# The last pass of a graph kernel: ScalarE copies both blocks of a pair in one step, and the row groups get four buffers

**Profiler page.** One profiled execution on the slowest core, in us unless ns is written; L12 is line 12 of the kernel. 1 busy time (PEld: TensorE's weight loads), 2 busy tenths in 40 slices (PEclk: granted clock), 3 DMA queues, 4 the chain that ended last, 5 costly groups with the idle time before them and its releaser, 6 DMA issues.

```text
span 2329.7 us, 55205 instructions
## 1 busy us (share of the span) xinstructions
PE 2030.8 (87%) x15614; PEld 1746.8 (75%) x15614; DVE 1652.4 (71%) x4033; ACT 1509.9 (65%) x2564; POOL 1618.8 (69%) x1702
## 2 busy tenths in 40 slices
PE   2799999999999998899999899999898599989985
PEld 2677777777777776777777777777777488888884
DVE  2877777777777774677677777777774767677675
ACT  0688787787777784587887878887886422222223
POOL 3577777777777775577777777777777366677662
PEclk8899999999999999899999999999999799999998
DMA  5333333333333333433333333333333111111111
GB/s 136 91 105 104 105 103 102 104 104 104 104 104 104 104 104 92 122 102 105 104 104 104 105 104 104 104 104 105 104 105 92 54 49 51 47 50 49 47 48 45
DMA packets 153926, 214.16 MB, mean 92 GB/s; under 512 B 72836, under 2 KB 106490, under 8 KB 153711
## 3 DMA queue, kind: packets, MB, share of 16 engines
q0 software_dynamic: 54032, 110.68, 17.6%
q1 hardware_dynamic: 92638, 98.41, 15.0%
q10 hardware_dynamic: 7168, 4.09, 0.8%
HBM read 202.89 MB, written 10.12 MB: 91 GB/s over the span
## 4 chain that ended last, share of the span: by engine, by line
POOL 38%; PE 25%; issue 23%; DVE 5%; ACT 3%; DMA 3%; POOLq 1%; DVEq 1%; SPq 0%; ACTq 0%
POOL gat L568 38%; PE ps L789 7%; PE ps L798 7%; PE ps L716 5%; DVE shot L1380 2%; PE ps L637 2%; PE ps L630 1%; PE ps L643 1%; DMA gat<-dst_row 1%; DMA gat<-p_dram,idx 1%; ACT away L998 1%; DMA cbase_dram<-cint 0%; DVE msg L1400 0%; PE ps L690 0%; ACT msg L1028 0%
## 5 line engine op out<-in xcount | busy, mean ns | idle before, releaser
L568 POOL DMA_INDIRECT gat<-p_dram,idx x1352 | 1290.5, 954 | 452.9 <-issue 410.2
L1380 DVE TENSOR_SCALAR shot<-ps,row_id 128x512 fp32r<-128x512 f16 x1254 | 851.0, 743 | 207.2 <-PE ps L716 123.6
L716 PE MATMUL ps<-shot,p_hi 128*128 128x512 f32 x1650 | 681.7, 413 | 3.0 <-issue 1.8
L716 PE MATMUL ps<-shot,p_lo 128*128 128x512 f32 x1650 | 661.6, 401 | 0.0
L568 POOL DMA_INDIRECT gat<-z_dram,idx x328 | 314.3, 958 | 167.8 <-issue 107.6
L630 PEld LDWEIGHTS ps<-rhs,lhs 96*128 96x128 f32 x3232 | 404.4, 193 | 35.0 <-ACT lhs L974 18.6
L630 PE MATMUL ps<-rhs,lhs 96*128 96x128 f32 x3232 | 413.2, 278 | 17.5 <-ACT lhs L974 17.5
L716 PEld LDWEIGHTS ps<-shot,p_hi 128*128 128x128 f32 x1650 | 320.9, 195 | 94.9 <-issue 30.5
L716 PEld LDWEIGHTS ps<-shot,p_lo 128*128 128x128 f32 x1650 | 320.9, 194 | 63.9
L998 ACT ACTIVATE away<-ids_row,row_neg 128x512 f32<-128x512 f16 x396 | 284.1, 717 | 21.7 <-PE ps L716 3.4
L1400 DVE TENSOR_TENSOR msg<-ps,gat 128x512 f32<-128x512 f32 (+2 forms) x404 | 229.7, 596 | 78.6 <-DMA gat<-p_dram,idx 43.9
(11 more groups left out here) (167 smaller groups left out, 2258.2 us busy)
## 6 DMA issues: line engine op xcount, KB each, us to landing
dbc<-dst_row SPq DMA_DIRECT2D x202, 256.0 KB
lhs<-eaT SPq DMA_DIRECT2D x202, 128.0 KB
gat<-p_dram,idx POOLq DMA_INDIRECT x1352
rhs<-q_dram SPq DMA_DIRECT2D x202, 32.0 KB
gat<-z_dram,idx POOLq DMA_INDIRECT x328
idx<-src_g SPq DMA_DIRECT2D x243, 4.0 KB
p_dram<-node_a ACTq DMA_DIRECT2D x12, 256.0 KB
q_dram<-node_b SPq DMA_DIRECT2D x12, 256.0 KB, 3.3
```

Source lines behind the costliest of these rows:

```text
L568: return pool.indirect_dma_start(out=out_, out_offset=None, in_=table, in_offset=bass.IndirectOffsetOnAxis(ap=index, axis=0))
L716: mm = nc.tensor.matmul(ps_own, table[:, t, :], shot_tile(k, t), start=(t == 0 and table is p_hi), stop=(t == HI - 1 and table is p_lo))
L1380: last = V.tensor_scalar(shot_tile(k, t), ps_ids, row_id[:, t:t + 1], None, ALU.is_equal)
```

**Starting point.**

| | before |
|---|---|
| median of three runs | 2332.76 us (2329.33 to 2332.82) |
| the profiled execution | 2331.31 us, span 2329.7 us |
| TensorE busy, 2050 to 2100 us | 44.78 of 50 us |
| VectorE, ScalarE, GpSimd busy there | 38.40, 15.02, 35.46 us |
| granted TensorE clock there | 0.97 |

**Task.**

```python
# x (3125,128); 103125 edges (src, dst) sorted by dst, with attributes (103125,32) and weights
h = x
for _ in range(2):                                        # passes 1 and 2
    e = concatenate([h[src], h[dst], edge_attr], -1)
    h = h + segment_sum(relu(e @ We1 + be1) @ We2 + be2, dst)
x = layernorm(x + h + bias0)
# the last pass: a graph convolution with symmetric norm
deg = segment_sum(w, dst); dinv = where(deg > 0, rsqrt(deg), 0)
out = segment_sum((x @ W1.T)[src] * (dinv[src] * w * dinv[dst])[:, None], dst) + bias1
return layernorm(x + relu(out) + x)
```

**Modification.** In the last pass ScalarE copies block 0, then the sums of the pair before, then block 1, all in the pair's own E step; before, block 1 was copied in the next E step, ahead of that step's block 0. The P groups get four row buffers instead of two (the two old ones and the two message buffers of the passes before), four index tiles, four weighted one-hot tiles and four placement tiles. The unweighted one-hot goes to one tile of its own. The waits are counted over four buffers. The instructions and their number per step stay the same.

```diff
@@ -23,6 +23,7 @@
 HI = -(-NODES // P)
 MID = HI * P // 2
 CYCLE = 6
+Z_SLOTS = 4
 OWN_FROM = 2
 BATCHES = (NG - OWN_FROM) // 3
 OWN_LAST = NG - 1
...
@@ -164,8 +165,9 @@
         gat = [sb(f"gat{s}", [P, CH, P]) for s in range(2)]
         msg = [sb(f"msg{s}", [P, CH, MW]) for s in range(2)]
         hot = sb("hot", [P, 4 * CH * LANES])
-        spot = [sb(f"spot{s}", [P, 2, W]) for s in range(2)]
+        spot = [sb(f"spot{s}", [P, 2, W]) for s in range(Z_SLOTS)]
         kept = sb("kept", [P, 2, MW])
+        zidx = [sb(f"zidx{s}", [P, CH], i32) for s in range(Z_SLOTS)]
         idxd = sb("idxd", [P, CH], i32)
         gatq = sb("gatq", [P, CH, P])
         own_ids = sb("own_ids", [P, 2, NG], f16)
...
@@ -177,6 +179,7 @@
         ids_row = sb("ids_row", [P, 4 * P], f16)
 
         flat = [hT, xTs]
+        z_rows = [gat[0][:, :, :], gat[1][:, :, :], msg[0][:, :, 0:P], msg[1][:, :, 0:P]]
 
 
         blocks = [adj[:, :, :], node_a[:, 0:HI, :]]
...
@@ -188,8 +191,9 @@
         picked = xTs_flat[:, 3 * NG * CH:4 * NG * CH]
         dgrp = gat[0][0:NG, :, :].bitcast(i32)
         dreal = gat[1][0:NG, :, :]
-        lane_hot = [[hot[:, (2 * s + j) * CH * LANES:(2 * s + j + 1) * CH * LANES].rearrange("p (c w) -> p c w", c=CH)
-                     for j in range(2)] for s in range(2)]
+        lane_hot = [hot[:, s * CH * LANES:(s + 1) * CH * LANES].rearrange("p (c w) -> p c w", c=CH) for s in range(2)]
+        z_hot = [hot[:, s * CH * LANES:(s + 1) * CH * LANES].rearrange("p (c w) -> p c w", c=CH) for s in range(Z_SLOTS)]
+        z_raw = away[:, 0:CH * LANES].rearrange("p (c w) -> p c w", c=CH)
         wide_hot = [hot[:, j * CH * W:(j + 1) * CH * W].rearrange("p (c w) -> p c w", c=CH) for j in range(2)]
 
         ps = ctx.enter_context(nc.psum_tensor("ps", [P, 8, 512], f32))
...
@@ -495,16 +493,17 @@
                     def load3(i, at, g, n):
                         if TURN[at] == "E":
                             return
-                        slot = TURN[:at].count("P") % 2
-                        sp.wait_ge(rows_in[slot][1], rows_of3(1, i, at, back=1))
-                        sp.dma_start(idx[slot][:, :], src_g[bass.ds(g, 1), :, :].rearrange("a p k -> (a p) k")
-                                     ).then_inc(idx_in[slot], 16)
+                        slot = TURN[:at].count("P") % Z_SLOTS
+                        if not (type(i) is int and n < Z_SLOTS):
+                            sp.wait_ge(z_rows_in[slot][1], (uses3(i, at) - 1) * (16 * HALF))
+                        sp.dma_start(zidx[slot][:, :], src_g[bass.ds(g, 1), :, :].rearrange("a p k -> (a p) k")
+                                     ).then_inc(zidx_in[slot], 16)
                     if p < 2:
                         groups(sp, load)
                     else:
                         turns(sp, load3)
-                        sp.wait_ge(rows_in[0][1], rows_before3(0, 1) + 16 * HALF * (P_LAST // 2))
-                        sp.dma_start(idx[0][:, :], src_g[NG - 1, :, :]).then_inc(idx_in[0], 16)
+                        sp.wait_ge(z_rows_in[0][1], 16 * HALF * (P_LAST // Z_SLOTS))
+                        sp.dma_start(zidx[0][:, :], src_g[NG - 1, :, :]).then_inc(zidx_in[0], 16)
                 with sp.Else():
                     sp.wait_ge(q_out, 16 * len(QUADS) * (min(p, 1) + 1))
                     sp.wait_ge(idx_in[0], 16 * (min(p, 1) + 1))
...
@@ -585,23 +584,23 @@
                                 rows(gat[s][:, c, :], table, idx[s][:, c:c + 1]).then_inc(rows_in[s][h], 16)
 
                     def gather3(slot, use, scattered):
-                        pool.wait_ge(idx_in[slot], 16 * use)
+                        pool.wait_ge(zidx_in[slot], 16 * use)
                         if scattered is not None:
                             pool.wait_ge(pscat_mm, scattered)
                         pool.sem_inc(passed, 1)
                         for c in range(CH):
-                            rows(gat[slot][:, c, :], table, idx[slot][:, c:c + 1]
-                                 ).then_inc(rows_in[slot][c // HALF], 16)
+                            rows(z_rows[slot][:, c, :], table, zidx[slot][:, c:c + 1]
+                                 ).then_inc(z_rows_in[slot][c // HALF], 16)
 
                     def step3(i, at, g, n):
                         if TURN[at] == "P":
-                            gather3(TURN[:at].count("P") % 2, used3(i, at),
-                                    None if type(i) is int and n < 2 else n - 1)
+                            gather3(TURN[:at].count("P") % Z_SLOTS, uses3(i, at),
+                                    None if type(i) is int and n < Z_SLOTS else n - (Z_SLOTS - 1))
                     if p < 2:
                         groups(pool, gather)
                     else:
                         turns(pool, step3)
-                        gather3(0, LAST_USE, P_LAST - 1)
+                        gather3(0, P_LAST // Z_SLOTS + 1, P_LAST - (Z_SLOTS - 1))
                 with pool.Else():
                     with pool.Fori(0, NG) as g:
                         pool.wait_ge(g_idx, 16 * (nth(p, g) + 1))
...
@@ -808,20 +807,21 @@
                                          ).then_inc(merge_mm, 1)
 
                     def scatter3(m, slot, i, at, added):
+                        z_slot = 0 if at is None else TURN[:at].count("P") % Z_SLOTS
                         for h in range(2):
-                            pe.wait_ge(rows_in[slot][h], rows_of3(h, i, at) if at is not None else
-                                       rows_before3(slot, h) + 16 * HALF * (P_LAST // 2 + 1))
+                            pe.wait_ge(z_rows_in[z_slot][h], 16 * HALF * (P_LAST // Z_SLOTS + 1) if at is None else
+                                       uses3(i, at) * (16 * HALF))
                         pe.wait_ge(photw_made, m + 1)
                         if not (type(m) is int and m < 2):
                             pe.wait_ge(plane_kept, m - 1)
                         if added is not None:
                             pe.wait_ge(sums_added, added)
-                        lane_sums(slot, 1, gat[slot], P, 0, CH).then_inc(pscat_mm, 1)
-
-                    def merge3(m, slot):
+                        lane_sums(slot, z_hot[z_slot], z_rows[z_slot], P, 0, CH).then_inc(pscat_mm, 1)
+
+                    def merge3(m, slot, z_slot):
                         pe.wait_ge(plane_kept, m + 1)
                         pe.wait_ge(pspot_made, m + 1)
-                        merge_lanes(slot, P).then_inc(pmerge_mm, 1)
+                        merge_lanes(slot, P, z_slot).then_inc(pmerge_mm, 1)
 
                     def step3(i, at, g, n):
                         r = TURN[:at].count(TURN[at])
...
@@ -1102,19 +1102,16 @@
                     if TURN[at] == "P":
                         keep_lanes3(n, r % 2)
                         return
-                    if not (start and r < 2):
-                        copy_sums(n - 2, start and r == 2)
-                    if not (start and r < 1):
-                        copy_block(n - 1, 1, (r + 1) % 2, start and r < 3)
                     if start and r == 1:
                         act.wait_ge(x_even, TILES // 2)
                         act.wait_ge(x_odd, TILES // 2)
                     copy_block(n, 0, r % 2, start and r < 2)
+                    if not (start and r < 1):
+                        copy_sums(n - 1, start and r == 1)
+                    copy_block(n, 1, r % 2, start and r < 2)
                     if start and r == 0:
                         twice_x()
                 turns(act, step3)
-                copy_sums(E_LAST - 2, False)
-                copy_block(E_LAST - 1, 1, 1, False)
                 copy_sums(E_LAST - 1, False)
                 keep_lanes3(P_LAST, 0)
             with act.Else():
...
@@ -1204,13 +1201,13 @@
                                        ).then_inc(chunk_ready, 1)
                 V.memset(xTs[:, NODES:NPAD], 0.0).then_inc(chunk_ready, 1)
 
-            def lane_one_hot(s, g):
-                return V.tensor_tensor(lane_hot[s][0], iota_row[:, 0:LANES].unsqueeze(1).to_broadcast([P, CH, LANES]),
+            def lane_one_hot(to, g):
+                return V.tensor_tensor(to, iota_row[:, 0:LANES].unsqueeze(1).to_broadcast([P, CH, LANES]),
                                        crel[:, bass.ds(g * CH, CH)].unsqueeze(2).to_broadcast([P, CH, LANES]),
                                        ALU.is_equal)
 
             def lane_weigh(s, g):
-                return V.tensor_tensor(lane_hot[s][1], lane_hot[s][0],
+                return V.tensor_tensor(z_hot[s], z_raw,
                                        ws[:, bass.ds(g * CH, CH)].unsqueeze(2).to_broadcast([P, CH, LANES]), ALU.mult)
 
             def place_lanes(s, g):
...
@@ -1448,14 +1445,17 @@
                                                    mcol[rows, bass.ds(g + m, 1)], None, ALU.is_equal)
                         last.then_inc(mrg_made, 1)
 
-                    def p_hots(g, m, slot, first):
```

(43 more changed lines are left out.)

**After the run.** The edit saved 1.6% of the run time.

| | before | after |
|---|---|---|
| median | 2332.5 us (4 runs, 2329.33 to 2332.82) | 2294.24 us (4 runs, 2293.11 to 2296.01) |
| ratio of the two | | 0.984, 95% interval 0.9823 to 0.9857 |
| span of the profiled run | 2329.7 us | 2291.6 us |

The kernel is 38.3 us faster, by 1.6%. The prediction said 2297 us.

The account below looks back on a forecast made before the run. The last pass was taken as bound by TensorE and nearly as tightly by GpSimd. About 34 us of copy waits plus perhaps 0.5 us per double step, capped at 41 by GpSimd, were taken as 36: 2297 us, between 2287 and 2313.

Parts of the forecast that it names:

- The wait for ScalarE after a single P step, 19 times 1.1 us, goes: Last pass, start of an E step: TensorE's 1.13 us wait for ScalarE's second-block copy mostly goes, 19 x 1.1 us.
- After a double P step the wait of 1.5 us for ScalarE goes too, 9 times, 13.5 us: Last pass, E step after a double P step: TensorE's 1.53 us wait for ScalarE's copy mostly goes, 9 x 1.5 us.
- Four placement tiles free perhaps 0.5 us each: Double P steps: four placement tiles free little of VectorE's hold by the merge, perhaps 0.5 us each.
- The first block's 4.44 us instead of 2.97 come partly from VectorE's lateness: First block after a double P step: 4.44 us instead of 2.97, partly because the merge held VectorE 5.78 us.
- GpSimd's 37.5 us of waits vanish and its gathers end near 2251 us: Last pass: four buffers nearly end GpSimd's 37.5 us of buffer or index waits; gathers end at 2251 us at the earliest.
- the floor of the kernel after: Last pass: GpSimd's 328 gathers with issue, 412.7 us together, set a floor; final products begin at about 2259 us.
- the cap of 41 us: Last pass: final products at about 2259 instead of 2299.9 us, set by GpSimd's gathers, cap the gain at 41 us.
- The strongest way to slower, lane copies queued behind the block copies: Scatter and merge wait on ScalarE, 0.5 us for each of 41 P groups, giving 2353 us; slower had chance 0.04.

**Why the prediction was right in size, and where its steps missed.**

The main cause: the last pass is bound by TensorE, which stood idle at the first block of each pair. After a single P step it waited about 1.1 us until ScalarE had copied the second block of the pair before out of the same PSUM banks. The new order of ScalarE ended that, for 21.3 us in the 20 distances between block sums without a double P step. After a double P step VectorE's one-hots mostly came last. Four tiles for one-hots and placements brought them sooner, and four row buffers kept the rows from being late in their place; the nine distances with a double P step fell by 14.6 us. With ScalarE's new order alone, and two buffers as before, the kernel went 28.4 us below the kernel before (2304.64 us); with the four buffers alone 11.5 us (2321.5 us); with both 38.3 us (2294.24 us).

- *The wait for ScalarE after a single P step, 19 times 1.1 us, goes: right.* The 20 distances between block sums without a double P step fell from 269.6 to 248.3 us in sum. With the order alone they were 247.9 us, with the buffers alone 269.7 us, so this part is the order's only.
- *After a double P step the wait of 1.5 us for ScalarE goes too, 9 times, 13.5 us: this step failed.* In the kernel before, the copy was done at 2127.23 us and VectorE's one-hots at 2127.61, and the matmuls started at 2127.76: the profile named ScalarE, but VectorE ended the wait. So it was in seven of the nine steps. With the order alone the wait stayed, 1.52 us for VectorE's one-hots, and the 9 distances fell by only 153.1 - 148.7 = 4.4 us. Even these come from the clock, which fell behind three of the nine steps instead of six; where it held, the distances were 15.7 to 16.3 us in both kernels. With the buffers alone the distances were 140.4 us in sum, with a wait of 1.06 us, now truly for ScalarE.
- *Four placement tiles free perhaps 0.5 us each: too small.* This is the term that was mis-sized. VectorE's placement waited for a merge on TensorE, and the load of the address for the next add came behind the placement, with VectorE idle for 0.75 us. The reason given for the small size, that the add waits for the same merge, holds, but placement and address are now done before the merge. So the one-hots of the next pair start 1.04 us behind the start of the merge instead of 2.00. With the new order in place, the four buffers shortened the 9 distances from 148.7 to 138.4 us, 10.3 us or 1.1 each; without it they gave 12.7 us, so the split between order and buffers depends on which comes first. Held to two one-hots and placements, the kernel after gave up all of it: its ratio to the kernel before was 0.9883, as with the order alone. Held to two row buffers, it gave up most of it (ratio 0.9872), in the four steps whose rows came late.
- *The first block's 4.44 us instead of 2.97 come partly from VectorE's lateness: the larger part was the clock.* The granted clock fell to 0.50 in that stretch. Where it stayed at 1.00 behind the same wait, the block took 3.6 us, two halves of 1.62 us with VectorE's lateness of about 0.4 us between. In the kernel after it took 3.6 us too, and the clock stayed at 1.00 behind all nine double P steps.
- *GpSimd's 37.5 us of waits vanish and its gathers end near 2251 us: right; that they are the floor of the kernel after: not so.* The last gather ended at 2252.98 us, with no wait for a buffer, and the final products began 9.0 us later, where 8 were estimated. But with seven gathers for each group instead of eight the kernel still took 2291.91 us; GpSimd then waited up to 4.59 us for TensorE. A half turn of the order (three pairs and four row groups) takes GpSimd 32 x 1.25 = 40.0 us and took TensorE 12.38 + 12.38 + 15.4 = 40.2 us, so the two ends lay close, and the cap of 41 us came out near the truth without being what set the time.
- *The strongest way to slower, lane copies queued behind the block copies, did not come.* TensorE's wait for the lane copy inside a double P step is 0.49 us before and after; the four block copies end while TensorE merges and scatters.

That the total of 36 us came so close to 38.3 is in part luck. The copy wait after double steps was given about 9 us too much, and the buffers' share there about 6 us too little (10.3 instead of 9 x 0.5). Some 2 us came ahead of the first block sums and after the last, which the prediction did not have, and 3 us were taken off for a floor of GpSimd that no run bears out.

**What to carry to other kernels.**

When a wait is about to be removed, look at everything that the waiting instruction needs, and when each of it was ready: the profile names one releaser, and here another engine was 0.4 us later still. Then removing the named one alone gains next to nothing, as after the double P steps. Copying a result out in the step that makes it, while the consumer does other work, was worth the idle time that the later copy caused only where nothing else was late, as after the single P steps. More buffers help an engine that is not the bottleneck only where its lateness reaches the bottleneck; here that was one step in three.

**What was not expected of the hardware.**

A wait of 1.5 us on TensorE could cost more than itself. In the kernel before, behind idle times of 0.49 and 1.53 us in a double P step, the granted clock fell to 0.50, the lower of its two levels (1.2 GHz of 2.4), and a block of 16 matmuls took 4.4 us instead of 2.97; with late rows (a wait of 2.31 us) it took 4.66 us. In the kernel after, with idle times of 0.49, 0.52 and 0.38 us in the same step, it stayed at 1.00.

The wait alone does not decide it. In the kernel before the clock fell behind six of nine double P steps; behind another, with nearly the same wait, it stayed at 1.00, as TensorE's timeline shows:

```profile
2039.89 1.61 PE L789 MATMUL ps<-khots,hT 128*128 128x200 f32 x8 [1.52 <-ACT adj L1083]
2041.87 1.62 PE L789 MATMUL ps<-khots,hT 128*128 128x200 f32 x8 [0.37 <-DVE hT L1435]
```

With ScalarE's new order alone it fell behind a wait of 0.95 us and held behind three of 1.48 to 1.52 us. What decides between them, these runs do not show.

The Trainium skill, page "TensorE: Matmul & The Clock Gate", Part 1, says that a gate sets the array's clock by how busy the engine has been, and names two states, 1.2 and 2.4 GHz. The traces here agree as far as they go: the granted clock of the last pass stands at 0.50 or 1.00, with values between only where a stretch of 2 us holds both, and in the middle of the pass (1870 to 2250 us) it fell only in or behind double P steps, in which TensorE had stood idle.
